# L1 attention's v.Wo as three float32r products of split operands, with new instruction orders

**Profiler page.** One profiled execution on the slowest core, in us unless ns is written; L12 is line 12 of the kernel. 1 busy time (PEld: TensorE's weight loads), 2 busy tenths in 40 slices (PEclk: granted clock), 3 DMA queues, 4 the chain that ended last, 5 costly groups with the idle time before them and its releaser, 6 DMA issues.

```text
span 372.1 us, 5983 instructions; the slowest of 8 cores (363.2 to 372.1 us)
## 1 busy us (share of the span) xinstructions
PE 331.5 (89%) x1991; PEld 260.9 (70%) x1998; DVE 264.6 (71%) x1045; ACT 186.5 (50%) x601; POOL 84.7 (23%) x120
## 2 busy tenths in 40 slices
PE   0989999998989779799999999999999898778884
PEld 0665785865768568688899999879797785565531
DVE  4754356554787687688889976778576678898887
ACT  2165553245455768777636542164665674442210
POOL 1431011321020300201515341011022145534100
PEclk9985565559868999899999999999999999999999
DMA  7970000000000000000000000000000000000001
GB/s 195 312 252 3 0 0 0 2 0 1 2 0 1 3 0 2 1 1 3 0 2 3 0 2 2 1 2 1 2 0 2 0 4 0 0 3 0 0 3 56
DMA packets 3943, 7.96 MB, mean 21 GB/s; under 512 B 447, under 2 KB 2555, under 8 KB 3784
## 3 DMA queue, kind: packets, MB, share of 16 engines
q1 hardware_dynamic: 3480, 6.48, 5.8%
q10 hardware_dynamic: 432, 1.10, 1.1%
HBM read 7.05 MB, written 0.52 MB: 20 GB/s over the span
## 4 chain that ended last, share of the span: by engine, by line
PE 62%; DVE 19%; ACT 10%; issue 3%; POOL 2%; DMA 2%; POOLq 0%; SPq 0%; DVEq 0%
PE PM L598 7%; PE PM L441 6%; PE PM L428 6%; PE PM L626 4%; PE PM L638 4%; PE PM L658 3%; DVE xc L1560 3%; PE PM L561 2%; PE PM L562 2%; PE PM L560 2%; PE PM L436 2%; PE PM L533 2%; PE PM L530 2%; ACT b_p L844 2%; PE PM L472 2%
## 5 line engine op out<-in xcount | busy, mean ns | idle before, releaser
L598 PE MATMUL PM<-wdn,m_h 128*128 128x128 f32 x256 | 32.2, 276 | 0.2
L598 PEld LDWEIGHTS PM<-wdn,m_h 128*128 128x128 f32 x256 | 30.4, 192 | 1.1 <-issue 0.7
L844 ACT ACTIVATE b_p<-PM,a_nm 128x128 f32<-128x128 f32 x64 | 17.7, 386 | 22.6 <-DVE a_nm L1271 22.6
L952 ACT ACTIVATE m_h<-PM 128x512 f32<-128x512 f32 x32 | 19.0, 597 | 17.5 <-PE PM L562 16.8
L441 PEld LDWEIGHTS PM<-m_h,b_p 128*128 128x128 f32 x128 | 21.8, 261 | 7.4 <-issue 6.0
L428 PE MATMUL PM<-m_h 64*128 64x512 f32 x32 | 25.2, 1092 | 0.0
L978 ACT ACTIVATE b_p<-PM,b_nm 128x128 f32<-128x128 f32 x64 | 22.6, 378 | 4.3 <-DVE b_nm L1435 4.2
L1142 POOL TENSOR_TENSOR m_h<-m_h 128x512 f32<-128x512 f32 x16 | 17.1, 1074 | 29.8 <-ACT m_h L952 29.8
L1407 DVE SCALAR_TENSOR_TENSOR xc<-PM,m_w,xc 128x128 f32<-128x128 f32 x56 | 18.9, 345 | 6.2 <-PE PM L598 5.4
L441 PE MATMUL PM<-m_h,b_p 128*128 128x17 f32 x128 | 22.2, 317 | 0.7 <-ACT b_p L852 0.6
L1560 DVE SCALAR_TENSOR_TENSOR xc<-PM,m_h,xc 128x128 f32<-128x128 f32 x64 | 20.2, 345 | 2.5 <-PE PM L778 1.6
(11 more groups left out here) (266 smaller groups left out, 935.4 us busy)
## 6 DMA issues: line engine op xcount, KB each, us to landing
vbd<-in_L_ffn_w_up_dram SPq DMA_DIRECT2D x2, 512.0 KB
wdn<-in_L_ffn_w_down_dram SPq DMA_DIRECT2D x1, 1024.0 KB
late<-in_late_dram SPq DMA_DIRECT2D x1, 728.0 KB
m_h<-in_x_dram SPq DMA_DIRECT2D x4, 128.0 KB, 6.7
vbd<-in_L_attn_Wq_dram SPq DMA_DIRECT2D x1, 512.0 KB
wo<-in_L_attn_Wo_dram SPq DMA_DIRECT2D x1, 512.0 KB
fw<-in_L_ffn_expert_w_dram SPq DMA_DIRECT2D x1, 512.0 KB
out_dram<-xc SPq DMA_DIRECT2D x4, 128.0 KB, 1.9
```

What stands on the lines that cost most here:

```text
L598: last = mm(ch.PB[:, f, (e % 4) * 128:(e % 4) * 128 + 128], ch.m_h[:, 2 * e + k, b * T:b * T + T], wdn[:, 2 * e + k, :], start=(k == 0), s ...
L844: last = f(ch.a_p[:, h, :], ch.PA[:, t, (h % 4) * T:(h % 4) * T + T], ACT.Exp, scale=HD0 ** -0.5, bias=ch.a_nm[:, h:h + 1])
L952: f(ch.m_hj[:, j, :], ch.PB[:, j % 2, :], ACT.Relu).then_inc(B["relu_r"].sem, 1)
```

**Starting point.**

- median of 3 runs: 374.49 us (372.13 to 375.25)
- profiled execution, slowest core (2): 372.1 us
- granted TensorE clock over the span, core 2 / core 3: 0.902 / 0.937
- span of core 3, the shortest: 363.2 us
- busy, of the span: PE, DVE, ACT, POOL: 89%, 71%, 50%, 23%
- v.Wo (L626) on PE: x32, 599 ns mean of one
- split of Wq for L1 (L1078 ACT, L1634 DVE), 1024 columns: 1.09 us, 1.21 us
- ScalarE copy of 128x256 out of PSUM (L829): 0.38 us

**Reference program.**

```python
x = x + _L0_attn_ref(_layernorm(x), ...)       # 8 heads, differential
x = x + _L0_xattn_ref(_layernorm(x), ctx, ...) # 3 rounds of slot attention with a GRU
x = x + _L0_ffn_ref(_layernorm(x), ...)        # 8 experts, top 2
x = x + _L1_attn_ref(_layernorm(x), ...)       # 8 query heads, one key/value head, causal
x = x + _L1_xattn_ref(_layernorm(x), ctx, ...) # 16 heads, strided keys
x = x + _L1_ffn_ref(_layernorm(x), ...)        # 8 dense experts with a gate

def _L1_attn_ref(x, Wq, bq, Wkv, bkv, Wo):
    q = (x @ Wq + bq).reshape(Bsz, Tlen, NUM_HEADS, HEAD_DIM)
    kv = x @ Wkv + bkv
    k, v = (kv[..., :HEAD_DIM], kv[..., HEAD_DIM:])
    ...
    probs = jax.nn.softmax(scores, axis=-1)
    attn = jnp.einsum('bhqk,bkd->bhqd', probs, v)
    out = jnp.transpose(attn, (0, 2, 1, 3)).reshape(Bsz, Tlen, NUM_HEADS * HEAD_DIM)
    return out @ Wo
```

**Modification.** Wo is no longer among the first loads. When the first low part of the up weights is made, it is loaded into the buffer that held them (`stage[0]`), and split by ScalarE and VectorE like the others; context keys and values of all chains (`c_ctx` on PE) wait for this seventh high part and sixth low part as well, since they write that buffer. Each chain's v is split into the buffers of the split tokens (`b_xh`, `b_xl`), once the last query product has read them, and v.Wo becomes `mm3`, three float32r products of 512 columns summed in PSUM. The strings of all four engines are different over their whole length, in every stage.

```diff
@@ -68,7 +68,7 @@
     "tokensT_ready": "A.xnT_r:3 S.snT_r:3 B.xnT_r:2 C.xnT_r:2",
     "probs_ready": f"A.p_r:{2 * GB} S.e_r:3 B.p_r:{2 * GB} C.p_r:{GB} C.fe_r:1",
     "probsT_ready": f"A.pt_r:{2 * GB} S.anT_r:3 B.pt_r:{2 * GB} C.pt_r:{GB} C.fwT_r:1",
-    "products_out_act": f"A.qT_r:1 A.css_r:1 A.cnT_r:1 A.vw_r:{GB} C.xk_r:1 C.xv_r:1 B.mt_r:1 B.relu_r:{NJ} B.v_r:1 B.vw_r:{2 * GB} C.xq_r:1",
+    "products_out_act": f"A.qT_r:1 A.css_r:1 A.cnT_r:1 A.vw_r:{GB} C.xk_r:1 C.xv_r:1 B.mt_r:1 B.relu_r:{NJ} B.v_r:1 B.vh_r:1 B.vw_r:{2 * GB} C.xq_r:1",
     "gates_ready": "S.gate_r:12",
     "slot_squares": f"S.sq_r:3 B.sqa_r:{NJ // 4}",
     "slots_normed": "S.sn_r:3",
@@ -81,7 +81,7 @@
     "slots_ready": "S.h_r:3",
     "residual_ready": f"A.o_r:{2 * GB} S.x2_r:1 B.w2_r:1 B.x3_r:{2 * GB} B.x4_r:{2 * GB} C.y0_r:1 C.y_r:{2 * GB}",
     "products_out_dve": f"A.kT_r:1 A.v_r:1 A.cve_r:1 A.cn_r:1 A.kq_r:1 C.xvl_r:1 C.kbd_r:1 C.vbd_r:{len(JT)} B.k_r:1 B.q_r:{H1}",
-    "low_parts_ready": "B.xl_r:2",
+    "low_parts_ready": "B.xl_r:2 B.vl_r:1",
     "squares_dve": f"B.sqv_r:{NJ // 4}",
     "variances_ready": "A.var_r:3 S.sve_r:3 B.var_r:2 C.var_r:2",
     "rstds_ready": "A.rstd_r:3 A.crs_r:1 S.srs_r:3 B.rstd_r:2 C.rstd_r:2",
@@ -103,30 +103,30 @@
 ORDER = {
     "pe": (
-        "aaabbabbaabbccawbcabcbbcacbabcbacabcbddacdbacdadcabbdbcdaacdbcbadcdbaabbbccbcadaaacdcadaacccacaacdbb"
+        "aaawabbccabdababcbabdccaadbccddadbbcaaccdbdbbdcdaccdabddabccbdcaadabdbbcccaaddbbdaccaababbabcddaaccb"
...
     "act": (
-        "waabbaabbcabcbbcacacbbwwwwbdacacdwadcbdcdacbbdbaadbbcbaaaccaaadcdccbbcdaccababccbdacaabbbbbaddccacbc"
+        "waabcbaaacbbbdcdwaawwccdwwwbbddaccabbddccadbdcadbcaadbbaccababaaaacbddcbcbbcdadadccdabddbccbacaadadab"
...
     "pool": (
-        "abcadbabbacccdbaddbbacaccabcdddbacdbcdabdbbcbbaccdacbadcdddcaadbcadbbcabcdadbacdbacacdad"
+        "abcdabaacbbdccddabcadbacbcddabcdabcdabcdabaaacbabbcbcccdadcddbddacbdacbadcbadcbadcbadcbd"
     ),
     "dve": (
-        "aaawwbabwbwcbcdcdadwcadbbaaaabbbbwcaabbcbbccaaccbbbbaaccawcacbwbdwbwbbababwbccdddccaaaaaadbdbbbbccdd"
+        "aawawwwbabbcwcbcdddcawadaabababbcbbaacccaadbbwcdcwdadawbcbwcadawdwccbbddbbddccaaccddbbddaaaaaccabbbd"
...
@@ -206,7 +206,7 @@
         wdn = sb("wdn", [128, NUP, 128])
         wq1_h, wq1_l = sb("wq1_h", [128, H1 * 128], F32R), sb("wq1_l", [128, H1 * 128], F32R)
         wkv1_h, wkv1_l = sb("wkv1_h", [128, 256], F32R), sb("wkv1_l", [128, 256], F32R)
-        wo1 = sb("wo1", [128, H1, 128])
+        wo1_h, wo1_l = sb("wo1_h", [128, H1 * 128], F32R), sb("wo1_l", [128, H1 * 128], F32R)
         fw = sb("fw", [128, NE, 128])
         fb = sb("fb", [NE, 128])
 
@@ -337,8 +337,11 @@
         cmask = stage[0][:, 1024:1152]
         SPLIT = ((wup_h[:, 0:1024], wup_l[:, 0:1024], wup[0]), (wup_h[:, 1024:2048], wup_l[:, 1024:2048], wup[1]),
                  (wq1_h[:], wq1_l[:], wq1), (wkv1_h[:], wkv1_l[:], wkv1), (mgate_h[:], mgate_l[:], mgate))
+        AGAIN = (wo1_h[:], wo1_l[:], stage[0][:, 0:1024])
+        HI, LO = len(SPLIT) + 2, len(SPLIT) + 1
 
         early_loaded, fused_loaded, late_loaded = sem("early_loaded"), sem("fused_loaded"), sem("late_loaded")
+        again_loaded = sem("again_loaded")
 
         set_vec = sem("set_vec")
         VALUES_SET, LNB_SET, ALL_SET = 6, 7, 8
@@ -350,7 +353,7 @@
         late_loads = [
             (late[:], a["late"]), (sel_in, a["c_sel"]), (cmask, a["c_cmask"]),
             (wup[0], a["L0_ffn_w_up"][:, 0:1024]), (wup[1], a["L0_ffn_w_up"][:, 1024:2048]), (wq1, a["L1_attn_Wq"]),
-            (wkv1, a["L1_attn_Wkv"]), (wdn[:], a["L0_ffn_w_down"]), (wo1[:], a["L1_attn_Wo"]),
+            (wkv1, a["L1_attn_Wkv"]), (wdn[:], a["L0_ffn_w_down"]),
             (fw[:], a["L1_ffn_expert_w"]), (fb[:], a["L1_ffn_expert_b"]),
         ]
         N_LATE = 16 * len(late_loads)
@@ -374,6 +377,8 @@
                 load_context(k)
             for place, weight in late_loads:
                 sp.dma_start(place, weight).then_inc(late_loaded, 16)
+            sp.wait_ge(lo_made, 1)
+            sp.dma_start(AGAIN[2].rearrange("p (h d) -> p h d", h=H1), a["L1_attn_Wo"]).then_inc(again_loaded, 16)
             for k, ch in enumerate(chains):
 
                 sp.wait_ge(*ch.C["y_r"].at(2 * GB))
@@ -621,10 +626,12 @@
                             yield
                             if b == 0:
                                 pe.wait_ge(*B["q_r"].at(H1 - 1 + f))
+                                pe.wait_ge(*B["vl_r"].at(1))
                             else:
                                 pe.wait_ge(*B["vw_r"].at(2 * b - 1 + f))
-                            mm(ch.PB[:, f, :], ch.v1T[:, b, :], wo1[:, 4 * f:4 * f + 4, :].rearrange("p h d -> p (h d)"),
-                               start=True, stop=True).then_inc(B["vw_ps"].sem, 1)
+                            cols = slice(512 * f, 512 * f + 512)
+                            mm3(ch.PB[:, f, :], (ch.b_xh[:, b, :], ch.b_xl[:, b, :]),
+                                (wo1_h[:, cols], wo1_l[:, cols])).then_inc(B["vw_ps"].sem, 1)
 
 
                 def b_scores(b, f):
@@ -695,8 +702,8 @@
                 def c_ctx():
                     yield
                     pe.wait_ge(late_loaded, N_LATE)
-                    pe.wait_ge(hi_made, len(SPLIT) + 1)
-                    pe.wait_ge(lo_made, len(SPLIT))
+                    pe.wait_ge(hi_made, HI)
+                    pe.wait_ge(lo_made, LO)
                     pe.wait_ge(ch.ctx_loaded, 32)
                     pe.wait_ge(*A["vw_r"].at(GB))
                     mm(ch.PX[:, 0, 0:GM], ywk, ch.cT[:].rearrange("p b m -> p (b m)"), start=True,
@@ -962,6 +969,10 @@
                     act.wait_ge(*B["v_ps"].at(1))
                     f(ch.v1T[:].rearrange("p b t -> p (b t)"), ch.PB[:, 1, 0:GT], ACT.Identity,
                       bias=vcol[:, V_BV1:V_BV1 + 1]).then_inc(B["v_r"].sem, 1)
+                    yield
+                    act.wait_ge(*B["v_r"].at(1))
+                    act.wait_ge(*B["q_ps"].at(H1))
+                    f(ch.b_xh[:], ch.v1T[:], ACT.Copy).then_inc(B["vh_r"].sem, 1)
                     for b in range(GB):
                         for h in range(2):
                             yield
@@ -1077,6 +1088,9 @@
                         act.wait_ge(late_loaded, N_LATE)
                     f(hi, w, ACT.Copy).then_inc(hi_made, 1)
                 f(sel[:], sel_in, ACT.Copy).then_inc(hi_made, 1)
+                yield
+                act.wait_ge(again_loaded, 16)
+                f(AGAIN[0], AGAIN[2], ACT.Copy).then_inc(hi_made, 1)
 
             threads = {name: programs(ch) for name, ch in zip("abcd", chains)}
             weave(ORDER["act"], w=split_weights(), **threads)
@@ -1426,6 +1440,12 @@
                                                vcol[:, V_BQ1 + h:V_BQ1 + h + 1], pe4, ALU.add, ALU.add).then_inc(B["q_r"].sem, 1)
 
 
+                def b_vlow():
+                    yield
+                    dve.wait_ge(*B["vh_r"].at(1))
+                    v.tensor_tensor(ch.b_xl[:], ch.v1T[:], ch.b_xh[:], ALU.subtract).then_inc(B["vl_r"].sem, 1)
+
+
                 def b_soft(b, f):
                     yield
                     dve.wait_ge(*B["s_ps"].at(2 * b + f + 1))
@@ -1469,6 +1489,7 @@
                     yield from b_norm(1, ch.x3)
                     yield from b_low(1)
                     yield from b_qk()
+                    yield from b_vlow()
                     yield from b_soft(0, 0)
                     for b in range(GB):
                         yield from b_soft(b, 1)
@@ -1632,6 +1653,9 @@
                     if i == 0:
                         v.tensor_copy(cmask16[:], cmask.unsqueeze(1).to_broadcast([128, 4, 128]))
                     v.tensor_tensor(lo, w, hi, ALU.subtract).then_inc(lo_made, 1)
+                yield
+                dve.wait_ge(hi_made, HI)
+                v.tensor_tensor(AGAIN[1], AGAIN[2], AGAIN[0], ALU.subtract).then_inc(lo_made, 1)
 
             threads = {name: programs(ch) for name, ch in zip("abcd", chains)}
             weave(ORDER["dve"], w=make_weights(), **threads)
```

More of the change, by code:

```diff
@@ L111 @@
+        "aacadcbbddabdbbadccccacbddbcdcaddabaadcbdbcbabcdccaadbddcadbabaadcabcdbadcbbcadbcaccdbdaddbcbaaabcad"
+        "cbbadcbbdcacacbdcaaadaabbcaadbdabbccabbcbcbbcbccbbcbbbccacccdccaadccaaadcaadcbdddbdadabdccddacdaadaa"
+        "cdaddadaabbddadbabbcaabaaddbbccbbcdbcddcbddcbddccdaccdccddabcbdbbdcaaccbdadacbdcbdabcdabdabdadbccbad"
+        "abcabaddccdcbbcbbadadaddcbcbcabdadadccbcaabadbccdcdabbabaaddcdcacacbdcbdcbbddbdbd"
     ),
     "act": (
-        "waabbaabbcabcbbcacacbbwwwwbdacacdwadcbdcdacbbdbaadbbcbaaaccaaadcdccbbcdaccababccbdacaabbbbbaddccacbc"
@@ L114 @@
-        "bcabdacdbdcaddcdbbcbabdbdccdbcacbacadbddddbacadcdcadbabdcbbabddaddcdcccdacdabdaadbabbbbbdbdbdbbbcddc"
-        "caccaccaaccadaacdddccdddbdddbddaaaaaccbbbbdbcbccdcccbcdddabdadbcdcdbbbaacaabdaabacdbcaabdbdadacbacdd"
-        "cbbadacacdbdcbaadcacbaccaddcaaddad"
```

(17 more changed lines are left out.)

**Effect.** The edit saved 5.7% of the run time.

The changed kernel takes 352.16 us (median of 4 runs, 350.96 to 354.37) against 374.33 us (372.13 to 375.25) in the same comparison: a ratio of 0.9434, 95% interval 0.9356 to 0.9512.

What follows compares the result with a forecast made beforehand. TensorE was taken as the limit where the change acts: 374.5 less 2.8 for the products plus 0.5 for v's split gives 372.2, and a 0.7 us lean on the order gives 371.5 us, range 364.5 to 377.5.

Steps and rivals of the forecast that it cites:

- The products: Sixteen plain v.Wo products of 0.86 us become float32r triples of 0.65 to 0.72 us; gain 2.2 to 3.4 us, taken as 2.8.
- the term for the order: A different order of the 28 to 47 us stage can give or take several us; 0.7 us taken as gain.
- The new steps: Splits of v per chain and of Wo on ScalarE and VectorE, plus Wo's later load; 0.5 us charged in all.
- v's split: After the last query product, a ScalarE copy and VectorE subtraction per chain; other chains cover most latency; 0.5 us charged.
- Wo's second load: Waits for the first low part (47.4 us before), gates only context keys and values, which should come later; charge 0.
- the lean: 0.7 us towards a gain from the early stage's new order, as less is loaded before the early splits.
- TensorE's room in the stage of the product: From 232 to 286 us TensorE is busy 53.72 of 54 us at full clock, so time removed there comes off the end.
- case for the other side: TensorE starved early, lower clock some 8 us longer, about 4 us; new waits 2 more: 378 us; slower by over 1%: 0.19.
- the clock matters early: TensorE runs at granted clock 0.50 from 28 to 47 us; core 3 (0.937) ended in 363.2 us, core 2 (0.902) in 372.1.

**Why the prediction was wrong.**

The prediction was 371.5 us; the kernel took 352.16 against 374.33 us. The products came out as forecast and are a small part; the term for the order, put at 0.7 us, was most of the result.

**The products.** Forecast: 2.8 us, from 0.65 to 0.72 us a triple in place of 0.86. Measured: 0.70 us a triple, 2.6 us over sixteen. Right.

**The new steps.** Forecast: 0.5 us for v's split, nothing for Wo's second load. The second load was done by 41.5 us and first needed at 92.7, so the charge of nothing was right. For v's split it depends on the order. With the old orders and the split steps put in where their inputs were ready, the kernel took 374.39 us, against 374.1 for the one before: 2.7 us of work gained and 3.5 us of new idle time in the middle stages, 3.1 of them right at v.Wo's products. That the other chains cover the split's latency, as the prediction had it, did not hold there. With the new orders the split adds 0.5 us of idle time in the middle, none of it at these products. The 0.5 was thus right only because the orders were changed along with it, which is luck: the prediction did not reckon with it.

**The orders: the failed step.** "A different order of that stage can give or take several us; I cannot tell which, and lean by 0.7 us to a gain." The term was put at 0.7 us with a range of several. The prediction looked at the order of the early stage alone, from 28 to 47 us, and only for what it does to the clock. With the new orders and everything else as in the kernel before, down to the plain product, the kernel took 358.42 us: the orders alone give 15.7 of the 22.2 us. That is the main cause. The reason given for the lean, that less is loaded early, is not what paid: in this run Wo is among the first loads as before. Of the 6.3 us between it and the changed kernel 2.9 show in the mean span of the cores, near the 2.6 of the products; the other 3.4 lie in how far the slowest core ends behind the mean, and why stays open. From the kernel before to the changed one, counted by matmul starts over the eight cores, idle time of TensorE fell from 51.8 to 36.6 us, the loss by the lower clock from 27.2 to 24.1, and the work from 275.4 to 272.7. Of the 15.2 us of idle time, 6.4 lie in the first attention and the context products, 2.9 in the slot rounds, 6.4 in the last 60 us of work, and the middle, where the product stands and where the prediction looked for room, got worse by 0.4.

**Where the orders gain.** The old order held chain d back: its first scores came at 57 us instead of 29, its last context product at 129 us instead of 102. At the other end chain b was ahead and done with its last expert products at 345 us, with c following at 356, a at 365 and d at 367; in the new order they are done at 334 (a), 339 (c), 345 (b) and 347 us (d). The new order brings the four chains through the last stages closer together, 62.8 us from the first cross score to the end in place of 80.1. With the new orders for the first half alone (cut where all chains stand nearly alike) the kernel took 361.27 us against 375.1, with the second half alone 364.73, and each kept its half of the lower idle time: 13.3 and 7.6 us up to the slot rounds with the first (before: 19.7 and 10.4), 13.1 us in the last 60 us of work with the second (before: 19.2). Both have the split product as well, with its 2.7 us. That the chains' distance is what makes the idle time is read from the starts; no run changed the distance alone, so it is the likely mechanism and not a shown one. Cut at 115 us, where chain d stands 13 TensorE steps apart in the two orders, either half gave only 3.3 to 3.5 us: in these runs a part of an order was worth its gain only from the state that it was made for.

**Why it was missed.** The prediction looked for TensorE's room in the stage of the product alone, and read it rightly there: the middle lost only 2.5 us. For the whole it made no count, and busy time shows too little of it: 89% busy, 40.6 us short of the span with 8.2 of them before the first matmul. But busy time contains stalls, since each matmul's duration runs past the start of the next. Counted from start to start, the kernel before lost 51.8 us between its first and last matmul and 27.2 us to the lower clock, 79 us of 369. The Trainium skill warns of it in "Perfetto Trace Analysis", in its opening note: matmul busy time is a bad metric of how close a kernel is to roofline, because matmuls are pipelined. The trace agrees, with 331.5 us busy on core 2 against 275.4 us of work and 31.9 us of lower clock, 24.2 us more than both.

**The clock.** The prediction expected the order to act through the clock. The loss fell by 3.1 us, in one profiled run of each kernel; since the old orders with the split product lost 25.0 in theirs, how much of the 3.1 is the orders' stays open. The prediction's case for the other side, TensorE starved early and at the lower clock for longer, did not come: idle time fell there. That the clock matters early was read rightly. Within the kernel before, core 3, with a mean clock of 0.937 against 0.902, ended 9 us ahead of core 2. Its last value product of the first attention began at 94.0 us instead of 102.7, and from there to the end the two cores took 269.2 and 269.4 us.

**What to carry to other kernels.**

When a diff replaces the whole issue order, price the order first: count what the limiting engine loses from start to start, by stage, and set the range by that loss, not by the few us of the edited operation. A split or a copy added to a fixed issue order can cost what it saves until the order makes room for it, so compare it under an order made for it and under the old one. To find which part of an order pays, cut where all streams stand at the same steps, renaming equal streams if need be; the cuts made elsewhere here measured mostly their own seam.

**What the runs showed of the hardware.**

Three float32r products of 512 columns took 0.70 us, 231 ns from one start to the next, where one of 256 takes 117: a little less than double. The plain float32 product of 512 columns took 0.86 us.

Most of the time at 1.2 GHz lies in the first attention and the context products, in every profiled run: more than half of it before 100 us. The clock's first fall from 2.4 to 1.2 GHz came 25 to 38 us into the span in the runs with the old orders up to there, TensorE having been busy 82 to 91% of the time since its first matmul, and at 33 to 56 us in those with the new ones, where it had been busy 95 to 99%. Being at work did not by itself bring the clock back up: TensorE was busy for 18.00 of the 18 us from 47 to 65 us in the changed kernel, at a granted clock of 0.50. The moment of the fall differs from core to core, and with it the span: in one run with the new orders and the plain product the cores end between 339.5 us (mean clock 0.955) and 357.0 us (0.902). The time of the slowest core therefore carries some us that belong to no instruction; the cores of the kernel before scatter as much (356.8 to 372.3 us in one run), and why those of the changed kernel lie closer together (344.9 to 351.4 us) stays open.
